# Attention and feed-forward block: the first batch's halves rotated and split one by one, side work and order tables rearranged

## The diff under test

Head: TensorE does 38 transposes of the identity before its first real work and projects the first half batch before it turns the second group. The fill of the k pads for slot 1 moves from GpSimd to VectorE; VectorE rotates and splits the first half batch before it normalises groups 2 and 3, and takes the third part of one of the first two halves itself. The late weights, scale and bias are loaded by SyncE's queue behind the rope tables instead of ScalarE's, and GpSimd scales the feed-forward weights earlier. The side tasks have another order, with five instead of three before the first units, and ScalarE saves two of them between the splits. Tables: 13 instead of 17 units of the first quad stand ahead of its banks, and nearly all other places of units, turns, value steps, saves and splits are new. Tail: the last groups' turns of the first three quads stand ahead of the third half batch's projection, not behind it.

```diff
--- before.py
+++ after.py
@@ -69,48 +69,48 @@
 
 AHEAD = None
 UNIT_BANK = [
-    [AHEAD, AHEAD, AHEAD, AHEAD, AHEAD, AHEAD, AHEAD, AHEAD, AHEAD, AHEAD, AHEAD, AHEAD, AHEAD, AHEAD, AHEAD, AHEAD, AHEAD, 36, 39, 39, 39, 40],
-    [4, 5, 6, 7, 9, 9, 12, 14, 14, 15, 15, 18, 19, 19, 20, 22, 23, 24, 26, 27, 27, 30],
-    [-4, -3, -2, -1, -1, 1, 3, 4, 5, 6, 7, 9, 11, 12, 12, 14, 15, 17, 20, 21, 22, 24],
-    [-9, -7, -5, -3, -1, 1, 3, 6, 7, 8, 10, 11, 13, 14, 17, 18, 18, 19, 21, 24, 25, 27],
-    [-9, -7, -5, -4, -2, 0, 2, 3, 3, 5, 7, 8, 10, 12, 12, 15, 16, 20, 21, 21, 23, 25],
-    [-10, -8, -6, -4, -3, -1, 0, 2, 3, 5, 7, 9, 9, 10, 12, 14, 17, 18, 21, 22, 24, 25],
-    [-9, -8, -5, -4, -2, 0, 1, 3, 9, 9, 10, 12, 14, 16, 17, 19, 21, 24, 26, 27, 28, 29],
-    [-6, -4, -2, 0, 1, 3, 4, 6, 8, 9, 10, 12, 14, 15, 17, 17, 21, 23, 25, 27, 32, 33],
+    [AHEAD, AHEAD, AHEAD, AHEAD, AHEAD, AHEAD, AHEAD, AHEAD, AHEAD, AHEAD, AHEAD, AHEAD, AHEAD, 36, 36, 36, 37, 37, 37, 39, 41, 43],
+    [8, 8, 8, 9, 9, 9, 12, 14, 15, 16, 18, 20, 21, 23, 25, 27, 28, 29, 30, 31, 32, 33],
+    [-2, 0, 2, 4, 5, 8, 9, 10, 12, 13, 15, 16, 16, 17, 19, 21, 22, 23, 25, 27, 28, 30],
+    [-4, -3, 0, 2, 3, 4, 7, 8, 10, 12, 12, 14, 14, 15, 17, 19, 21, 23, 25, 25, 27, 29],
+    [-6, -4, -2, -1, 1, 2, 3, 5, 6, 8, 10, 11, 12, 13, 15, 17, 18, 19, 22, 23, 24, 27],
+    [-7, -6, -5, -3, -2, -1, 3, 3, 4, 6, 8, 9, 10, 11, 13, 14, 17, 18, 20, 20, 23, 26],
+    [-9, -7, -5, -3, -2, 1, 2, 4, 6, 6, 10, 10, 11, 13, 14, 15, 18, 19, 22, 22, 25, 28],
+    [-7, -5, -4, -2, 0, 1, 2, 5, 5, 8, 10, 11, 13, 13, 16, 18, 20, 22, 24, 26, 29, 30],
 ]
 TURN_BANK = [
-    [AHEAD, 41],
-    [31, 39],
-    [15, 39],
-    [26, 36],
-    [25, 38],
-    [18, 35],
-    [28, 39],
-    [9, 39],
+    [AHEAD, 44],
+    [15, 40],
+    [27, 39],
+    [29, 38],
+    [30, 38],
+    [21, 37],
+    [14, 36],
+    [14, 37],
 ]
 VALUE_BANK = [
-    [13, 14, 22, 26, 28, 33, 34, 35, 39, 41],
-    [11, 12, 16, 21, 26, 32, 38, 40, 43, 48],
-    [17, 18, 18, 20, 26, 27, 31, 33, 36, 38],
-    [10, 14, 18, 20, 21, 25, 31, 33, 37, 43],
-    [9, 15, 19, 23, 26, 31, 35, 38, 41, 42],
-    [9, 16, 22, 26, 28, 29, 29, 35, 38, 41],
-    [9, 14, 15, 19, 29, 35, 39, 42, 45, 48],
-    [15, 18, 20, 25, 29, 32, 34, 35, 35, 35],
+    [7, 8, 13, 27, 29, 31, 33, 39, 44, 45],
+    [15, 16, 19, 22, 27, 31, 36, 39, 43, 47],
+    [13, 14, 20, 23, 26, 29, 34, 37, 40, 46],
+    [12, 17, 21, 23, 27, 30, 33, 37, 39, 43],
+    [9, 11, 15, 19, 22, 26, 32, 37, 41, 43],
+    [10, 13, 17, 19, 24, 28, 33, 36, 39, 43],
+    [12, 15, 21, 27, 33, 35, 37, 40, 43, 44],
+    [11, 20, 22, 26, 29, 32, 35, 37, 37, 38],
 ]
 SAVE_BANK = [
-    [24, 41],
-    [18, 50],
-    [18, 38],
-    [17, 43],
-    [19, 42],
-    [23, 41],
-    [16, 48],
-    [22, 53],
+    [24, 48],
+    [19, 46],
+    [20, 46],
+    [21, 42],
+    [15, 43],
+    [17, 45],
+    [24, 44],
+    [23, 43],
 ]
-SPLIT_BANK = [[-3, -1], [-26, 3], [-31, -5], [-26, -15], [-22, -17], [-22, -19], [-11, -7], [-31, -10]]
-LATE_SPLIT = [[-2, 8, 14], [-2, 10, 17], [19, 30, 38], [22, 30, 40]]
-LATE_BANK = [[5, 12], [8, 14], [22, 32], [26, 34]]
+SPLIT_BANK = [[-3, 8], [-25, 0], [-36, -1], [-37, -11], [-11, -11], [-19, -16], [-21, -21], [-24, -24]]
+LATE_SPLIT = [[-2, -2, 11], [-2, 10, 23], [8, 17, 35], [11, 22, 45]]
+LATE_BANK = [[1, 4], [7, 28], [26, 30], [28, 49]]
 
 
 def place(i, bank):
@@ -149,17 +149,17 @@
 
 HALVES = [(0, 0), (0, 1), (1, ORDER[QUADS - 1][0])]
 LAST_HALF = ORDER[QUADS - 1][1]
-PROJECT_BANK = [264, 274, 293]
-TURN_FIRST = 293
+PROJECT_BANK = [269, 276, 296]
+TURN_FIRST = 292
 GROUPS = 2
 TURNED = QUAD * (DH + 1)
 
 
-TASKS = [("late", 4), ("late", 5), ("v", 0), ("v", 1), ("ffn", 0), ("ffn", 1), ("late", 6), ("late", 7),
+TASKS = [("v", 0), ("ffn", 0), ("late", 4), ("late", 5), ("v", 1), ("ffn", 1), ("late", 6), ("late", 7),
          ("max", 0)]
-FIRST_TASKS = 3
-
-TASK_AFTER = {(3, 0): 0, (3, 1): 0, (4, 0): 1, (4, 1): 1, (5, 0): 2, (5, 1): 3, (6, 0): 4, (6, 1): 4, (7, 0): 5, (7, 1): 5, (8, 0): 7}
+FIRST_TASKS = 5
+
+TASK_AFTER = {(5, 0): 0, (5, 1): 1, (6, 0): 2, (6, 1): 2, (7, 0): 3, (7, 1): 3, (8, 0): 8}
 LATE = 4
 
 
@@ -272,9 +272,11 @@
         vec_in = sem("vec_in")
         ident_ready = sem("ident_ready")
         cmask_ready = sem("cmask_ready")
-        pads_ready = sem("pads_ready")
+        pads1_ready = sem("pads1_ready")
+        pads2_ready = sem("pads2_ready")
         wq_scaled = sem("wq_scaled")
         cb_scaled = sem("cb_scaled")
+        va_set = sem("va_set")
         ln_step = sem("ln_step")
         rstd_step = sem("rstd_step")
         rstd_ready = sem("rstd_ready")
@@ -287,7 +289,7 @@
         part1 = sem("part1")
         rest1 = sem("rest1")
         part2 = sem("part2")
-        part3 = sem("part3")
+        part3 = [sem(f"part3_{c}") for c in range(2 * LATE)]
         scratch_out = [sem(f"scratch_out{r}") for r in range(4)]
         pads0_ready = sem("pads0_ready")
         task_filled = sem("task_filled")
@@ -353,11 +355,17 @@
             for half in range(2):
                 cols = slice(half * HALF, (half + 1) * HALF)
                 sp.dma_start(rope_sb[:, :, cols], rope[:, :, cols]).then_inc(rope_in[half], 16)
+            sp.dma_start(w_sb[:, 4:7, :], weights[:, 4:7, :]).then_inc(w_late_in, 16)
+            sp.dma_start(scb_sb[:, :], scb.partition_broadcast(P)).then_inc(vec_in, 16)
+            sp.dma_start(bias_sb[:, :], bias.partition_broadcast(P)).then_inc(vec_in, 16)
 
             def store_part(c, n):
 
                 tok = c // 2 * HALF
-                sp.wait_ge((part1, part2, part3)[n], c + 1)
+                if n < 2:
+                    sp.wait_ge((part1, part2)[n], c + 1)
+                else:
+                    sp.wait_ge(part3[c], 1)
                 for m in (n, PARTS + n) if c % 2 == 0 and n < 2 else (n,):
                     sp.dma_start(scratch[c % 2][:, m, :, tok:tok + HALF], part(c, n)).then_inc(scratch_out[c // 2], 16)
 
@@ -411,10 +419,11 @@
             store_parts(1)
             sp.wait_ge(scratch_out[1], 16 * ROUND_DMAS)
             load_stack(0, 1)
-            sp.wait_ge(pads_ready, 4)
+            sp.wait_ge(pads1_ready, 2)
             load_stack(1, 0)
             load_stack(1, 1)
             store_shifts(0, 0)
+            sp.wait_ge(pads2_ready, 2)
             load_stack(2, 0)
             load_stack(2, 1)
             store_shifts(0, 1)
@@ -469,7 +478,7 @@
                     .then_inc(ready, 1)
 
             pads(qs, 0, 0.0, pads0_ready)
-            pads(qs, 1, 0.0, pads_ready)
+            pads(qs, 1, 0.0, pads1_ready)
             for g in range(4):
                 bt = slice(4 * g, 4 * g + 4)
                 pool.wait_ge(ln_step, 2 * g + 2)
@@ -481,14 +490,19 @@
             pool.affine_select(out=cmask[:, SEQ - P:SEQ], in_=cmask[:, SEQ - P:SEQ],
                                compare_op=ALU.is_ge, fill=LOWEST, base=0, pattern=[[-1, P]],
                                channel_multiplier=1).then_inc(cmask_ready, 1)
-            pads(ks, 1, TWO_MINUS_ONES, pads_ready)
+            pool.wait_ge(vec_in, 32)
+            pool.wait_ge(w_late_in, 16)
+
+            pool.tensor_scalar(scb_sb[:, :], scb_sb[:, :], 1.0 / 127.0, None, ALU.mult).then_inc(cb_scaled, 1)
+            pool.wait_ge(cb_scaled, 1)
+            pool.tensor_tensor(w_sb[:, 6, :], w_sb[:, 6, :], scb_sb[:, :], ALU.mult).then_inc(cb_scaled, 1)
 
             def third_part(c):
                 pool.wait_ge(part2, c + 1)
                 if c >= LATE:
                     pool.wait_ge(scratch_out[c // 2 - 2], 16 * ROUND_DMAS)
                 left = rest[:, c % 2, :] if c < LATE else raw(c, 1)
-                pool.tensor_tensor(part(c, 2), left, part(c, 1), ALU.subtract).then_inc(part3, 1)
+                pool.tensor_tensor(part(c, 2), left, part(c, 1), ALU.subtract).then_inc(part3[c], 1)
 
             def rotate(c, m):
 
@@ -505,11 +519,13 @@
                 pool.tensor_tensor(raw(c, 1), raw(c, 0), part(c, 0), ALU.subtract).then_inc(late_rest, 1)
 
             third_part(0)
-            third_part(1)
             third_part(2)
             third_part(3)
-            pads(qs, 2, 0.0, pads_ready)
-            pads(ks, 2, TWO_MINUS_ONES, pads_ready)
+            pads(qs, 2, 0.0, pads2_ready)
+            pads(ks, 2, TWO_MINUS_ONES, pads2_ready)
+            pool.memset(va[:, :, :, :], 0.0).then_inc(va_set, 1)
+            pool.wait_ge(va_set, 1)
+            pool.memset(va[:, :, :, DH:DH + 1], 1.0).then_inc(va_set, 1)
             for half in range(2):
                 pool.wait_ge(rope_in[half], 16)
 
@@ -560,14 +576,6 @@
                                    x_sb[:, tiles, :].rearrange("p t d -> p (t d)"),
                                    ffn_sb[:, n // 2, (n % 2) * HALF:(n % 2 + 1) * HALF], ALU.add).then_inc(xb_ready, 1)
 
-            pool.wait_ge(vec_in, 32)
-            pool.wait_ge(w_late_in, 16)
-
-            pool.tensor_scalar(scb_sb[:, :], scb_sb[:, :], 1.0 / 127.0, None, ALU.mult).then_inc(cb_scaled, 1)
```

(78 more changed lines are left out.)

## The computation

```python
xn = _layernorm(x, axis=-1)
x = x + attn(xn, wq, wk, wv, wo) + ffn(xn, CB, SCB, bias)

def attn(x, wq, wk, wv, wo):              # B, N, D = 2, 1024, 128; H = 16, d_k = 8
    Q, K, V = (split_heads(x @ w.T) for w in (wq, wk, wv))
    Q, K = _rope(Q, 10000.0), _rope(K, 10000.0)
    scores = jnp.einsum('bhqd,bhkd->bhqk', Q, K) / math.sqrt(d_k)
    scores = jnp.where(causal_mask, -jnp.inf, scores)
    out = jnp.einsum('bhqk,bhkd->bhqd', jax.nn.softmax(scores, axis=-1), V)
    return merge_heads(out) @ wo.T

def ffn(x, CB, SCB, bias):
    return jnp.einsum('bsk,nk->bsn', x, CB) * (SCB * (1.0 / 127.0)) + bias
```

## Baseline

| | us |
|---|---|
| median of 3 runs | 269.99 |
| lowest, highest | 269.52, 271.2 |
| the profiled execution's own time | 271.12 |
| its span in the trace | 269.4 |
| TensorE matmul busy | 241.3 (90%) |
| VectorE busy | 218.3 (81%) |
| ScalarE busy | 183.4 (68%) |
| GpSimd busy | 106.0 (39%) |

### One profiled run, no edit

One profiled execution on the slowest core, in us unless ns is written; L12 is line 12 of the kernel. 1 busy time (PEld: TensorE's weight loads), 2 busy tenths in 40 slices (PEclk: granted clock), 3 DMA queues, 4 the chain that ended last, 5 costly groups with the idle time before them and its releaser, 6 DMA issues.

```text
span 269.4 us, 10069 instructions
## 1 busy us (share of the span) xinstructions
PE 241.3 (90%) x4256; PEld 119.0 (44%) x4256; DVE 218.3 (81%) x592; ACT 183.4 (68%) x360; POOL 106.0 (39%) x171
## 2 busy tenths in 40 slices
PE   0697699786989999999999999999999999999944
PEld 0343583123334443564454444545544554354342
DVE  5999145989999999989899899899698998891243
ACT  0416535036878679987678877888895889999701
POOL 7643912804895783439044014304300430260300
PEclk9999799779999999999999999999999999999979
DMA  7505748830000558238007300820750040011511
GB/s 204 195 18 139 203 109 157 150 69 4 6 2 21 142 157 187 38 107 151 10 2 195 66 4 5 209 52 2 195 148 4 2 124 2 2 43 42 157 31 51
DMA packets 23557, 22.95 MB, mean 85 GB/s; under 512 B 2756, under 2 KB 20548, under 8 KB 23512
## 3 DMA queue, kind: packets, MB, share of 16 engines
q1 hardware_dynamic: 22936, 21.72, 32.6%
q10 hardware_dynamic: 576, 0.59, 0.8%
HBM read 13.70 MB, written 8.39 MB: 82 GB/s over the span
## 4 chain that ended last, share of the span: by engine, by line
PE 71%; DVE 15%; DMA 6%; ACT 2%; POOL 2%; issue 2%; SPq 1%; ACTq 0%
PE psA L898 22%; PE psB L898 22%; PE psV L970 21%; DVE prod L783 9%; PE psA L1006 2%; PE psB L886 2%; DMA x_sb<-x 2%; DMA rest<-o_scratch 1%; ACT ring L690 1%; DVE xn L741 1%; DMA ks<-k_scratch 1%; DVE rest L796 1%; DVE prod L768 1%; PE psB L881 1%; DVE stats L731 1%
## 5 line engine op out<-in xcount | busy, mean ns | idle before, releaser
L783 DVE CUSTOM_DVE_ANT_0 prod<-psA,cmask 128x128 f32<-128x128 f32 (+7 forms) x256 | 178.6, 754 | 27.9 <-PE psA L898 26.8
L690 ACT ACTIVATE ring<-psB 128x512 f32<-128x512 f32 x288 | 153.5, 608 | 39.8 <-PE psB L898 38.8
L898 PE MATMUL psA<-ks,qs 128*32 128x512 bf16 (+3 forms) x1536 | 94.8, 334 | 7.2 <-DVE mx L783 6.3
L898 PE MATMUL psB<-qs,ks 128*32 128x512 bf16 (+3 forms) x1536 | 100.3, 330 | 0.9 <-ACT ring L690 0.8
L970 PE MATMUL psV<-ring,va 128*32 128x512 f32 (+3 forms) x768 | 76.0, 486 | 0.1
L898 PEld LDWEIGHTS psB<-qs,ks 128*32 128x32 bf16 x1536 | 39.7, 97 | 51.6 <-ACT ring L690 27.2
L543 POOL TENSOR_SCALAR_AFFINE_SELECT ring<-ring 128x512 f32<-128x512 f32 x64 | 39.6, 635 | 56.6 <-ACT ring L690 56.4
L898 PEld LDWEIGHTS psA<-ks,qs 128*32 128x32 bf16 x1536 | 34.5, 97 | 47.0 <-DVE mx L783 27.8
L523 POOL CAST shifts<-mx 128x16 bf16<-128x16 f32 x16 | 3.1, 196 | 75.7 <-DVE mx L783 75.7
L970 PEld LDWEIGHTS psV<-ring,va 128*32 128x32 f32 x768 | 22.2, 110 | 16.1 <-issue 8.9
L783 DVE DVE_READ_ACCUMULATOR2_ANT mx<- 128x1 f32 x256 | 21.3, 83 | 0.0
(11 more groups left out here) (86 smaller groups left out, 161.0 us busy)
## 6 DMA issues: line engine op xcount, KB each, us to landing
qs<-q_scratch SPq DMA_DIRECT2D x48, 96.0 KB
ks<-k_scratch SPq DMA_DIRECT2D x48, 96.0 KB
o_scratch<-ot SPq DMA_DIRECT2D x12, 256.0 KB, 2.5
q_scratch<-ot SPq DMA_DIRECT2D x20, 128.0 KB, 2.5
k_scratch<-ot SPq DMA_DIRECT2D x12, 128.0 KB, 2.5
x_sb<-x SPq DMA_DIRECT2D x4, 256.0 KB, 4.7
rope_sb<-rope SPq DMA_DIRECT2D x2, 512.0 KB, 6.1
rot<-o_scratch SPq DMA_DIRECT2D x3, 256.0 KB, 3.5
```

The lines of the kernel that those rows point to most:

```text
L690: act.activation(ring[:, s % P_RING, k * HALF:(k + 1) * HALF], bank_b(e % B_RING), ACT.Exp)\
L783: last = dve.tensor_tensor_reduce(masked_scores[:, u % 2, at:at + w], psA[:, (u % 2) * SEQ + at:(u % 2) * SEQ + at + w], cmask[:, SEQ - w: ...
L898: mm = pe.matmul(psum[strip:strip + STRIP, at:at + size], keys[:, strip:strip + STRIP], queries, start=True, stop=True)
```

## Expected

The prediction took TensorE to set the pace from about 70 to 250 us, behind a serial head, so only an earlier start and less idle time could gain: 270.0 - 5.5 (head) - 1.3 (tail) = 263.2 us, range 259.5 to 267.3.

## Measured

The edit saved 3.8% of the run time.

| | before, us | after, us |
|---|---|---|
| median | 270.43 | 260.35 |
| lowest, highest | 269.52, 271.2 | 259.88, 260.38 |
| the profiled execution's own time | 271.12 | 259.88 |
| its span | 269.4 | 258.2 |
| TensorE, VectorE, ScalarE, GpSimd busy | 241.3, 218.3, 183.4, 106.0 | 240.1, 218.7, 183.6, 103.6 |

The ratio is 0.9624, with a 95% interval from 0.9589 to 0.966. In a later session, beside the experiments, the same two kernels stood at 0.9668 (0.9617 to 0.972). The busy times hardly moved: the change took idle time away, not work.

The account below looks back on a forecast made before the run.

Parts of the forecast that it names:

- The first projection pieces run at half rate: First projection round in the head: the first eight pieces run at half speed; 38 added turns save TensorE about 3.5 us.
- The first product near 12.4: VectorE in the head: its first product starts near 12.4 instead of 15.27, 2.9 us earlier, ahead of normalising groups 2 and 3.
- The first stack near 27.5: Head, store and reload: the first stack lands near 27.5 instead of 31.81.
- the first wide unit near 39 instead of 45.56: Start of the wide score units on TensorE: some 6.5 us earlier, with two or three side tasks run during the loads.
- 5.5 of these 6.5 us kept at the end: Whole kernel: 5.5 us of the first wide unit's earlier start lasts to the end, VectorE being the next limit.
- The tail's turns, 2 us, less 0.7 for a later save: Tail: turns moved into the wait ahead save about 2 us, the last half 0's later save costs 0.7, net 1.3.
- The rival: 13 units ahead starve the score stream: Score stream: 13 units ahead instead of 17 starve it on maxima, about 273 us; slower was given a chance of 0.05.

## Looking back

### Why the time fell inside the range and the terms were wrong

The prediction was 263.2 us with a range from 259.5 to 267.3; measured were 260.35. The direction held, and the time lies in the range; the gain was 10.1 us where 6.8 were forecast. The prediction named the earlier head as the source of nearly all the gain, and gave the order tables none, except as a risk. That division was wrong.

**The main cause is two parts together, about equal: an earlier head, and order tables that postpone VectorE's maxima.** With the new code and all old tables the kernel took 265.23 us (0.9864 of the kernel before), with the old code and all new tables 267.09 (0.9902), with both 0.9624 in one session and 0.9668 in another. So beside the new head (and tail) the tables are worth 2.0 to 2.4%, 5 to 6.5 us, and the head and tail beside the new tables 2.3 to 2.8%, 6 to 7.5 us; alone they bring 1.0 and 1.4%. The two alone add up to 2.4%, both together bring 3.3 to 3.8%: part of the gain needs both. With the old code and the new tables, TensorE waited 3.0 us in one place for a store, which the changed kernel waited for 0.2 and 1.7 us.

**What the tables do.** They put fewer of VectorE's maxima in front of the same exponentials. A bank is one piece of 512 columns of shifted scores, whose exponential ScalarE takes; a quad is four heads. ScalarE's first copy of psV, the finished first half of the first quad, comes behind 25 banks in every version. Between the first maximum of 640 columns, the first that needs the second half's stack (the split q and k rows that the scores are made from), and this copy VectorE is the limit: it was busy 31.4 of 33.2 us with the new code and the old tables, and 28.5 of 28.8 us in the changed kernel. Its maxima in these stretches (xcount is the number, then the us busy and the mean ns, then the us idle before them), first with the old tables, then in the changed kernel:

```profile
L802 DVE CUSTOM_DVE_ANT_0 prod<-psA,cmask 128x640 f32<-128x640 f32 (+7 forms) x44 | 32.5, 799 | 1.8 <-PE psA L918 1.6
L802 DVE CUSTOM_DVE_ANT_0 prod<-psA,cmask 128x640 f32<-128x640 f32 (+7 forms) x41 | 29.3, 778 | 0.3
```

Three maxima fewer, each of 896 columns, take 3.0 us off VectorE's busy time (31.4 to 28.5), and its idle time shrinks by 1.5 us; the stretch is 4.4 us shorter. Some of the idle time may be the clock's: TensorE stood at half for 10.2 us with the old tables and for 6.9 in the changed kernel. A kernel with the new tables but 17 units ahead had it at half for 10.3 us and its first copy still 4.1 us before that of the old tables. What the tables are worth at full clock throughout is not shown, as no trace with the old ones has it.

The lead grows up to 92 us. The groups of ScalarE's exponentials and VectorE's maxima from 0 to 92 us, first of the kernel before:

```profile
L783 DVE CUSTOM_DVE_ANT_0 prod<-psA,cmask 128x128 f32<-128x128 f32 (+7 forms) x80 | 51.4, 701 | 13.6 <-PE psA L898 13.3
L690 ACT ACTIVATE ring<-psB 128x512 f32<-128x512 f32 x40 | 22.0, 599 | 17.4 <-PE psB L898 17.3
```

of the new code with the old tables:

```profile
L802 DVE CUSTOM_DVE_ANT_0 prod<-psA,cmask 128x128 f32<-128x128 f32 (+7 forms) x84 | 54.3, 706 | 10.4 <-PE psA L918 10.0
L697 ACT ACTIVATE ring<-psB 128x512 f32<-128x512 f32 x43 | 23.7, 599 | 17.7 <-PE psB L918 17.6
```

of the changed kernel:

```profile
L802 DVE CUSTOM_DVE_ANT_0 prod<-psA,cmask 128x128 f32<-128x128 f32 (+7 forms) x87 | 56.7, 715 | 8.6 <-PE psA L918 8.2
L697 ACT ACTIVATE ring<-psB 128x512 f32<-128x512 f32 x53 | 29.0, 620 | 13.1 <-PE psB L918 12.9
```

and of the kernel with new rows for the first two quads only:

```profile
L811 DVE CUSTOM_DVE_ANT_0 prod<-psA,cmask 128x128 f32<-128x128 f32 (+7 forms) x86 | 55.8, 712 | 8.9 <-PE psA L927 8.6
L706 ACT ACTIVATE ring<-psB 128x512 f32<-128x512 f32 x47 | 26.0, 619 | 17.7 <-PE psB L927 17.4
```

By 92 us the head alone brings 3 banks and 4 maxima; the tables bring 10 banks more beside 3 maxima more. From 92 us on the changed kernel does its other 235 banks, up to the last copy of psV, in 153.9 us, 0.655 us a bank, the kernel before its 248 in 164.3, 0.663. At that pace the 13 banks of the lead are 8.6 us, an estimate from these rows, and most of the 10.4 us by which the last copy is early (256.30 and 245.87).

What the tables do is to run up a debt. The old row of quad 1 has 17 units of maxima in front of bank 24 of quad 0, the new one 14: these are the three that the rows above miss. The debt must be carried on: with new rows for the first two quads and old ones for the rest, the first copy of psV is as early as in the changed kernel (70.81 and 70.77), but quad 2's old row then asks for its maxima at the old places. VectorE's rows between the first and the second copy count 33 maxima instead of 28, TensorE stood idle for 2.6 of these 22.6 us, the second copy comes at 93.43 instead of 88.56, and the kernel took 267.8 us, all but the time of before. With all old rows and the same head it was 265.23 us, so a debt called in at once costs more than none at all; how much of that belongs to the debt and how much to two tables that were not made for each other stays open. The new rows pay it back slowly: the last unit of quads 1 to 5 stands at banks 33, 30, 29, 27 and 26 of the quad ahead, instead of 30, 24, 27, 25 and 25. VectorE has the room for it there: it was busy 73.4 of 80 us between 100 and 180 before, and is 75.8 now. That it is the units' places and not those of the values, saves and splits in the same rows rests on these counts; they were not changed one without the other.

**Point by point.**

- *The first projection pieces run at half rate, 3.5 us of TensorE time.* Six pieces were slow, not eight as the sum had it: they went from 5.36 to 2.81 us, and the two behind them were at the full rate already in the kernel before:

```profile
16.55 1.02 PE L852 MATMUL psV<-xnT,w_sb 128*128 128x512 f32 x2
```

  So 2.5 us of TensorE time stood there, an estimate from these rows. Without the 38 transposes the first maximum of 640 columns was 2.05 us later. The number of slow pieces is not fixed: the old code with the new tables, whose head is that of the kernel before, had two at 1154 and 1061 ns, one at 674 and the rest at 592 or 593. Its projection was done 1.5 us sooner, yet its first maximum of 640 columns came only 0.5 us sooner (45.50 and 46.00). So in the old head most of the slow time lay in slack. The Trainium skill, page "TensorE: Matmul & The Clock Gate", in its part on the clock gate, has TensorE start at 1.2 GHz and go to 2.4 after sustained work; the pieces' medians of 1061 and 593 ns before and after agree.
- *The first product near 12.4.* It started at 12.57. With the normalisations of groups 2 and 3 put back in front it started at 15.88, the kernel took 263.07 us instead of 259.76 to 260.35; this order is the larger of the two parts of the head that were measured alone.
- *The first stack near 27.5, and the first wide unit near 39 instead of 45.56, 6.5 us earlier.* This step failed. By the trace's landing records the stack's last transfer was in at 28.5, 3.3 us earlier than before (31.81) and not 4.3. The first score unit began at 31.08, only 0.9 us earlier, since TensorE still had its five side tasks to do (a task from 29.13 to 31.15 stands on the chain). The first unit of 640 columns began on TensorE at 40.98, after a wait of 1.08 us for VectorE's maxima; its stack's last load had landed at 39.2. The rows of TensorE, before and after:

```profile
45.49 0.73 PE L898 MATMUL psA<-ks,qs 128*32 128x512 bf16 x16
40.98 0.46 PE L918 MATMUL psA<-ks,qs 128*32 128x512 bf16 x8 [1.08 <-DVE mx L802]
```

  That is 4.5 us, and its maximum moved from 46.00 to 41.97, 4.0 us. A stack that is in sooner is worth only what TensorE and VectorE have not filled.
- *5.5 of these 6.5 us kept at the end.* By the first copy of psV the head alone was ahead by 3.2 us (78.65 and 75.42, old tables in both), and beside the new tables by 2.9 to 3.3 us (73.64, and 70.77 and 70.32). The rest of the 7.9 us there, 4.7 to 5.0, came from the tables, which the sum had at nothing. This is the term that it lacked.
- *The tail's turns, 2 us, less 0.7 for a later save.* Also failed. With the turns put behind the projection again the kernel took 260.57 us beside 259.76, within the spread of the runs, and the chain from the projection to the end was 6.7 us beside 6.4 and 7.3. Before, the chain showed 3.00 us for one group of TensorE work; a long piece on the chain is not the same as what an earlier start of a part of it saves. From the last copy of psV to the end it was 10.8 us with the old tail and 10.3 to 10.5 us with the new one in the four traces that have the clock at full there, and 11.7 to 13.1 us in the six that do not: the clock moved the tail more than the turns did.
- *The rival: 13 units ahead starve the score stream.* No. With 17 ahead the time was the same, 259.71 us beside 259.76.

By the places in the traces the sum had two terms too large (head 5.5, measured 3.2 at the first copy; tail 1.3 net, measured at most 0.6) and one missing (tables, 4 to 5 at the first copy and more behind it). The missing one was the larger. That the time still came to lie within the range is in part luck: errors of opposite sign made up for each other.

### What to carry to other kernels

When two engines take turns as the limit, ask of a new order not only when each stage starts but how much of the slower engine's work stands in front of each unit of output: work that can be postponed into a later stretch where that engine idles is a gain in its own right, and later stages must be postponed with it, or the first old one takes the gain back. Before crediting an early load, look at what else its consumer has still to do. And find a few events that exist in every variant of the kernel: their places in the traces told the parts apart here where whole times, spread by up to 6.5 us, did not. The clock of the runs must be laid beside these places: a stretch at half clock moves them too.

### What the runs showed of the hardware

A store of 8 KB took 5.92 us from issue to landing behind stack loads of 96 KB each. The chain of the changed kernel in the later session shows the row:

```profile
98.21 0.62 SPq L389
...
98.87 5.92 DMA qs<-shiftsT
...
104.93 0.40 PE psB L918 x4
```

SyncE had issued two stacks from 92.3 to 98.8, about 0.4 us for each load, and the maxima's store came right behind; TensorE waited for it:

```profile
PE psB L918 <- DMA qs<-shiftsT: 1.7, 1, 1.7
```

The same wait was 3.0 us with the old code and the new tables (the store took 6.75 us there), 2.2 with the turns behind the projection, 0.4 with groups 2 and 3 normalised first, and 0.2 in the first profile of the changed kernel (4.39 us). The changed kernel alone had it at 0.2 and at 1.7, so the order leaves this transfer little slack, and it is a part of the spread between runs. The Trainium skill, page "DMA: Bandwidth & Descriptors", section on queues, rings and completion order, says that an engine's descriptors are consumed in ring order; that a small store waits behind the loads agrees with this.

TensorE's two clock levels show in its pieces at the start: in the kernel before six pieces of one shape took 1014 to 1141 ns and started 0.86 us apart; from 16.55 us on they took 592 or 593 ns and started 0.43 us apart. The table of busy time prints a granted clock of 1.00 for 8 to 16 us all the same. The trace's first record of the clock starts at 16.5 us, and the table takes the clock as full where it has no record. The durations are the thing to read there.
